# Adaptive-norm transformer block: the feed-forward products, final sum and store of a tile placed in the following slot

### What is the reference?

```python
# x: (8, 1024, 512), float32
mod = (_silu(L0_c) @ L0_wmod).reshape(8, 6, 1, -1)
sa, ca, ga, sb, cb, gb = (mod[:, 0], mod[:, 1], mod[:, 2], mod[:, 3], mod[:, 4], mod[:, 5])
...                                    # ga, gb: magnitude at least 0.25
h = _layernorm(x) * (1 + ca) + sa
x = x + ga * attn(h)                   # 16 heads: 128-wide window, compressed blocks, 2 selected blocks,
                                       # mixed by three gates, then @ Wo + bo
h = _layernorm(x) * (1 + cb) + sb
x = x + gb * ffn(h)
return x

def ffn(x):
    base_out = x @ base_W.T + base_b
    shared_out = (x @ shared_A.T) @ shared_B.T
    gate = softmax(x @ router_W.T + router_b)          # 6 experts, the best 2 kept and normalised
    routed_out = sum_e sparse_w[e] * ((x @ routed_A[e].T) @ routed_B[e].T)
    return base_out + shared_out + routed_out
```

### Which lines change?

The units F and ZT of a slot, and the final sum and the store, now belong to the tile before the one whose Y, H2T and Z the slot does. The first loop slot of element 0 only moves the semaphores on for them; `last` makes F and ZT twice, the second time as F2 and ZT2. The residual x1 becomes a ring of two buffers, the final sum goes to a buffer of its own (t1), and the load of xc waits for a router step instead of the store. The order of units in the banks and the order of calls on PE, ACT, POOL and DVE are written anew in every kind of slot, the heads too. The arithmetic is unchanged.

```diff
-SLOT_ORDER = [("Y", 1), ("Q", 0), ("K", 1), ("QT", 0), ("G", 0), ("H2T", 0), ("Z", 0), ("KT", 1),
-              ("F", 0), ("ZT", 1), ("V", 1), ("HT", 0)]
+SLOT_ORDER = [("F", 0), ("ZT", 1), ("Y", 1), ("Q", 0), ("K", 1), ("QT", 0), ("G", 0), ("H2T", 0),
+              ("Z", 0), ("V", 1), ("KT", 0), ("HT", 0)]
...
-        x1 = sb("x1", [P, D])
+        t1 = sb("t1", [P, D])
+        x1 = sb("x1", [P, 2, D])
...
                 if T > 1:
-                    sp.wait_ge(d_out, 16 * T)
+                    sp.wait_ge(r_ok, R_STEPS * (T - 2) + 2)
                 sp.dma_start(xc[:, t % 2, :], x[b, t * P:(t + 1) * P, :]).then_inc(d_xc[t % 2], 16)
...
             # PE, a loop slot
                 cs_scores(b, s)
+                feed(seg, b, t, [0, 1, 2, 3])
+                feed_low(seg, b, t, [0])
+                window_scores(b, s, 0)
+                transpose_z(seg, b, t)
+                feed_low(seg, b, t, [1, 2, 3])
                 output(seg, b, t, [0])
-                window_scores(b, s, 0)
+                feed_up(seg, b, t)
                 output(seg, b, t, [1, 2, 3])
                 output_low(seg, b, t, [0, 1, 2, 3])
                 project(seg, b, t, "Q", 0, [0, 1, 2, 3])
                 window_scores(b, s, 1)
-                project(seg, b, t, "K", 1, [0, 1])
+                project(seg, b, t, "K", 1, [0, 1, 2])
                 transpose_rot(seg, b, t, Ta, "QT", ra, 1)
+                project(seg, b, t, "K", 1, [3])
                 transpose_window(b, s, 0)
                 gate_logits(seg, b, t, [0, 1, 2, 3])
-                project(seg, b, t, "K", 1, [2, 3])
                 transpose_h2(seg, b, t)
                 window_values(b, s, 0)
                 transpose_window(b, s, 1)
                 transpose_cs(b, s, 0)
                 lora_down(seg, b, t)
+                project(seg, b, t, "V", 2, [0])
                 cs_values(b, s, 0)
                 window_values(b, s, 1)
                 transpose_cs(b, s, 1)
+                transpose_window(b, s, 2)
                 transpose_rot(seg, b, t, Ta, "KT", kr, 2)
-                feed(seg, b, t, [0, 1])
-                transpose_window(b, s, 2)
-                feed(seg, b, t, [2, 3])
-                feed_low(seg, b, t, [0, 1, 2])
-                transpose_z(seg, b, t)
-                feed_low(seg, b, t, [3])
-                transpose_window(b, s, 3)
-                feed_up(seg, b, t)
-                project(seg, b, t, "V", 2, [0, 1])
+                project(seg, b, t, "V", 2, [1, 2])
                 transpose_cs(b, s, 2)
                 transpose_h(seg, b, t + 1, Ta + 1)
-                project(seg, b, t, "V", 2, [2, 3])
+                transpose_window(b, s, 3)
                 transpose_cs(b, s, 3)
+                project(seg, b, t, "V", 2, [3])
...
             # PE, a slot of the last element
                 cs_scores(b, s)
-                output(seg, b, t, [0, 1])
+                output(seg, b, t, [0])
+                feed(seg, b, t, [0])
                 window_scores(b, s, 0)
-                output(seg, b, t, [2, 3])
+                output(seg, b, t, [1, 2, 3])
                 output_low(seg, b, t, [0, 1, 2, 3])
+                transpose_z(seg, b, t)
+                feed(seg, b, t, [1, 2, 3])
                 window_scores(b, s, 1)
                 transpose_window(b, s, 0)
                 transpose_h2(seg, b, t)
+                window_values(b, s, 0)
+                feed_low(seg, b, t, [0, 1, 2, 3])
+                transpose_window(b, s, 1)
+                feed_up(seg, b, t)
                 lora_down(seg, b, t)
-                feed(seg, b, t, [0, 1, 2])
...
             # DVE, a loop slot
                 cs_mask(b, s)
                 cs_max(b, s)
                 window_max(b, s, 0)
+                final(seg, b, t)
                 residual(seg, b, t)
                 window_weights(b, s, 0)
                 rope(seg, b, t, "Q")
                 window_max(b, s, 1)
                 cs_factor(b, s)
-                ln_scale(x1[:], mvc, vec, xc[:, t % 2, :], lnc, lncp, NT * b + t)
+                ln_scale(x1[:, t % 2, :], mvc, vec, xc[:, t % 2, :], lnc, lncp, NT * b + t)
                 gates_soft(seg, b, t, Ta, 0)
                 split_probs(b, s, 0)
+                window_weights(b, s, 1)
                 rope(seg, b, t, "K")
                 split_probs(b, s, 1)
+                ln_a(seg, b, s - 1, Ta + 1, s)
+                split_probs(b, s, 2)
                 router(seg, b, t, 0)
-                window_weights(b, s, 1)
                 sum_q(seg, b, t, Ta)
+                split_probs(b, s, 3)
+                gates_soft(seg, b, t, Ta, 1)
                 router(seg, b, t, 1)
-                split_probs(b, s, 2)
-                ln_a(seg, b, s - 1, Ta + 1, s)
-                final(seg, b, t)
-                gates_soft(seg, b, t, Ta, 1)
-                split_probs(b, s, 3)
                 sum_keys(Ta, t)
...
             # PE, last
+                transpose_z(seg, b, t)
                 output(seg, b, t, [0, 1, 2, 3])
                 output_low(seg, b, t, [0, 1, 2, 3])
+                feed(seg, b, t, [0, 1, 2, 3])
+                feed_low(seg, b, t, [0, 1, 2, 3])
+                feed_up(seg, b, t)
                 transpose_h2(seg, b, t)
                 lora_down(seg, b, t)
-                feed(seg, b, t, [0, 1, 2, 3])
...
+                feed(seg, b, t + 1, [0, 1, 2, 3])
+                feed_low(seg, b, t + 1, [0, 1])
+                transpose_z(seg, b, t + 1)
+                feed_low(seg, b, t + 1, [2, 3])
+                feed_up(seg, b, t + 1)
```

More of the change, by code:

```diff
@@ L422, in load_gates @@
                     sp.wait_ge(xb_ok, NT * b + 1)
+                    load_gate(b, 2)
+                    sp.wait_ge(*m_done_at("loop", b - 1, "Y", NT - 1))
+                    load_gate(b, 0)
                 else:
                     sp.wait_ge(d_scr, 16 * 3)
[L425 to L428, removed]
+                    for i in (2, 0, 1):
+                        load_gate(b, i)
             def load_out():
@@ L474, in batch @@
                         load_xc(NT * b + s, b, s)
+                    if s == 2 and b:
+                        sp.wait_ge(*m_done_at("loop" if a else "epi", b, "F", 0))
+                        load_gate(b, 1)
                 if a:
@@ L762, in transpose_z @@
                 pe_.transpose(ps[0:NZ + 1, 0:P], zr[:, :], ident).then_inc(full, 1)
             def feed(seg, b, t, chunks=range(NC)):
-                ps, _ = m_target(seg, b, "F", t)
+                name, c = "F" if t < NT else "F2", NT * b + t - 1
+                ps, _ = m_target(seg, b, name, t)
                 if chunks[0] == 0:
[L768 to L774, removed]
+                    pe_.wait_ge(*m_free_at(seg, b, name, t))
@@ L776, in feed_low @@
+                if c < 0:
+                    return
+                if chunks[0] == 0:
+                    pe_.wait_ge(h2hi_ok, c + 2)
+                for k in chunks:
+                    if c == 0:
+                        pe_.wait_ge(wflo_ok, k + 2)
+                    pe_.matmul(ps[:], h2_hi[:, k, :], wbt_hi[:, k, :], start=(k == 0), stop=False)
+                    pe_.matmul(ps[:], h2_hi[:, k, :], wbt_lo[:, k, :], start=False, stop=False)
             def feed_low(seg, b, t, chunks=range(NC)):
-                ps, _ = m_target(seg, b, "F", t)
+                name, c = "F" if t < NT else "F2", NT * b + t - 1
@@ L779, in feed_low @@
+                ps, _ = m_target(seg, b, name, t)
+                if c < 0:
+                    return
                 if chunks[0] == 0:
-                    pe_.wait_ge(h2lo_ok, NT * b + t + 2)
-                for c in chunks:
-                    pe_.matmul(ps[:], h2_lo[:, c, :], wbt_hi[:, c, :], start=False, stop=False)
+                    pe_.wait_ge(h2lo_ok, c + 2)
+                for k in chunks:
+                    pe_.matmul(ps[:], h2_lo[:, k, :], wbt_hi[:, k, :], start=False, stop=False)
@@ L784, in feed_up @@
             def feed_up(seg, b, t):
-                ps, full = m_target(seg, b, "F", t)
-                pe_.wait_ge(*m_done_at(seg, b, "ZT", t))
-                if t == 0 and b == 0:
+                name, z, c = ("F", "ZT", NT * b + t - 1) if t < NT else ("F2", "ZT2", NT * b + t - 1)
+                ps, full = m_target(seg, b, name, t)
+                pe_.wait_ge(*m_done_at(seg, b, z, t))
+                if c < 0:
+                    pe_.sem_inc(full, 1)
+                    return
+                if c == 0:
@@ L795, in first_slot @@
                 Ta = NT * ba + t
+                feed(seg, b, t, [0, 1])
                 window_scores(b, 1, 0)
-                project(seg, b, t, "Q", 0, [0, 1, 2])
-                project(seg, b, t, "K", 1, [0])
+                transpose_z(seg, b, t)
+                feed(seg, b, t, [2, 3])
+                project(seg, b, t, "Q", 0, [0, 1])
+                feed_low(seg, b, t, [0, 1, 2, 3])
+                project(seg, b, t, "Q", 0, [2])
```

(70 more changed lines are left out.)

374 lines of the change are left out of this document (184 added, 190 removed).

### Where does the old version spend its time?

The page is one execution under the profiler, slowest core; times in us unless marked ns, Lnnn a source line. Parts: engine busy times, 40 slices in busy tenths (PEclk is TensorE's granted clock), DMA queues, the critical chain, the costliest instruction groups (busy, mean ns, idle before and its releaser), DMA issues.

```text
span 2227.3 us, 49222 instructions
## 1 busy us (share of the span) xinstructions
PE 2023.9 (91%) x18028; PEld 1465.2 (66%) x18028; DVE 1793.5 (81%) x4806; ACT 1327.9 (60%) x4658; POOL 878.8 (39%) x843
## 2 busy tenths in 40 slices
PE   6988999899999999989999999999999999987876
PEld 3656667666676766667666666766766676665554
DVE  4668888878987888878897788878898788886775
ACT  2346666556665666655666566655666566655654
POOL 1534444334442444334443344434444344432232
PEclk9999999999999999989999999999999999997888
DMA  6210100101011010110001001010001100010000
GB/s 215 63 44 20 30 25 29 44 25 30 20 34 44 20 30 25 33 40 25 25 25 53 15 30 30 30 39 25 29 20 34 44 25 25 29 32 23 20 20 20
DMA packets 43537, 77.56 MB, mean 35 GB/s; under 512 B 7314, under 2 KB 7314, under 8 KB 43299
## 3 DMA queue, kind: packets, MB, share of 16 engines
q1 hardware_dynamic: 32034, 56.85, 8.9%
q10 hardware_dynamic: 11264, 17.57, 2.1%
HBM read 53.38 MB, written 16.83 MB: 32 GB/s over the span
## 4 chain that ended last, share of the span: by engine, by line
PE 51%; DVE 34%; ACT 6%; issue 5%; POOL 2%; DMA 1%; SPq 1%; DVEq 0%; ACTq 0%; POOLq 0%
DVE ps_s L1791 6%; PE ps_o L685 5%; PE ps_t L660 5%; DVE wmax L1796 4%; PE ps_o L715 4%; PE ps_m L558 3%; PE ps_m L560 3%; PE ps_m L559 3%; PE ps_s L679 3%; PE ps_m L755 3%; PE ps_m L773 3%; PE ps_m L774 3%; PE ps_m L782 3%; PE ps_s L636 3%; PE ps_m L790 2%
## 5 line engine op out<-in xcount | busy, mean ns | idle before, releaser
L1182 ACT ACTIVATE pw<-ps_s,wmax 128x128 f32<-128x128 f32 x1024 | 359.3, 380 | 229.6 <-DVE wmax L1796 227.8
L558 PE MATMUL ps_m<-w_hi,h_hi 128*128 128x512 f32 x768 | 340.8, 444 | 8.6 <-DVE h_lo L1927 4.8
L1192 ACT ACTIVATE pw<-pw,wden 128x128 f32<-128x128 f32 x1024 | 313.7, 400 | 30.5 <-DVE wden L1806 30.5
L560 PE MATMUL ps_m<-w_hi,h_lo 128*128 128x512 f32 x768 | 303.2, 395 | 0.0
L559 PE MATMUL ps_m<-w_lo,h_hi 128*128 128x512 f32 x768 | 302.4, 394 | 0.0
L1182 ACT ACTIVATION_READ_ACCUMULATOR pw<-ps_s,wmax 128x1 f32 x1024 | 225.5, 220 | 0.0
L1817 DVE COPY_PREDICATED pT<-keep_prev,ps_t 128x512 f32<-128x512 uint32 x224 | 166.0, 741 | 68.9 <-PE ps_t L660 68.4
L1478 POOL TENSOR_TENSOR css<-css,cden 128x256 f32<-128x256 f32 (+7 forms) x128 | 123.1, 982 | 207.0 <-DVE cden L1856 207.0
L558 PEld LDWEIGHTS ps_m<-w_hi,h_hi 128*128 128x128 f32 x768 | 145.3, 189 | 71.7 <-issue 44.3
L1819 DVE COPY_PREDICATED pT<-keep_own,ps_t 128x512 f32<-128x512 uint32 x256 | 185.3, 724 | 1.0 <-issue 0.3
L685 PE MATMUL ps_o<-pT,v_s 128*32 128x128 f32 x3840 | 168.3, 283 | 13.8 <-DVE pT L1817 8.9
(11 more groups left out here) (213 smaller groups left out, 4791.4 us busy)
## 6 DMA issues: line engine op xcount, KB each, us to landing
xa<-x_in SPq DMA_DIRECT2D x65, 256.0 KB, 2.7
xc<-x_in SPq DMA_DIRECT2D x64, 256.0 KB, 2.7
out<-xc ACTq DMA_DIRECT2D x64, 256.0 KB, 2.0
gbc<-gate_rows SPq DMA_DIRECT2D x24, 256.0 KB, 3.4
pw<-wmod_in SPq DMA_DIRECT2D x3, 1024.0 KB, 8.2
pT<-wmod_in SPq DMA_DIRECT2D x3, 1024.0 KB, 7.2
qT<-wqkv_in SPq DMA_DIRECT2D x2, 1024.0 KB, 13.6
cv_two<-csv SPq DMA_DIRECT2D x16, 128.0 KB, 3.1
```

Source lines behind the costliest of these rows:

```text
L558: pe_.matmul(ps[:], h_hi[:, c, :], w_hi[:, col, c, :], start=(c == 0), stop=False)
L560: mm = pe_.matmul(ps[:], h_lo[:, c, :], w_hi[:, col, c, :], start=False, stop=(c == NC - 1))
L1182: ins = act.activation(pw[:, hw, :], ps_w[:, j, i, 1, :], ACT.Exp, bias=wmax[:, hw:hw + 1], accum_out=wden[:, 0, hw:hw + 1])
L1192: act.activation(pw[:, hw, :], pw[:, hw, :], ACT.Copy, scale=wden[:, 2, hw:hw + 1]).then_inc(wn_ok, 1)
```

### How fast was the old version?

| What | Value |
|---|---|
| Median of 3 runs (range) | 2219.99 us (2219.48 to 2226.52) |
| Profiled execution: its own time, its span | 2229.21 us, 2227.3 us |
| Busy PE, DVE, ACT, POOL | 91%, 81%, 60%, 39% of the span |
| Mean granted TensorE clock | 0.967 |
| Chain that ended last | PE 51%, DVE 34%, ACT 6%, issue 5%, POOL 2% |
| One matmul of the base product (L773), 32 of them from 2000 us on: lowest, median, highest | 392, 628, 776 ns |
| DMA | mean 35 GB/s, DMA share near 0.1 after the first 100 us |

### Faster or slower?

The kernel now needs 5.0% less time.

The changed kernel takes 2111.12 us (median of 4 runs, 2108.72 to 2115.09) against 2222.97 us of the kernel before, measured with it: a ratio of 0.9499, 95% interval 0.9474 to 0.9523.

The account below looks back on a forecast made before the run. The prediction took PE to bound the loop and the chain through scores, exponentials and norm to bound the last element. It took 20 us (loop) and 15 us (last element) off 2220 us: 2185 us, range 2148 to 2228 us.

Parts of the forecast that it names:

- PE bounds the loop: Loop: PE is busy for 235.5 of 250 us at clock 0.98, so the change can only save idle time there.
- the waits of 19.3 us for the bank of V and 18.2 us for rotated Q: Loop, 400 to 2100 us: PE's waits at the first output product and before rotated Q's transpose; both should mostly go.
- half of the 37 us: Loop: of 37 us of removed waits, 20 us counted as saved, since DVE is busy and its chains keep their length.
- 100 us as the most that the loop could gain: Loop: every matmul stays, so only idle time can be saved, about 6% of some 1700 us.
- the last element is bound by the chain: Last element: the chain through scores, exponentials and norm binds, not PE, busy 75 of 100 us at clock 0.83.
- 39 us of waits: Last element: waits of 19.6, 13.5 and 5.8 us for exponentials, transposed norm and norm, filled by feed-forward work; 15 us saved.
- the wait for the values of an element's first tile: First tile of an element: PE's wait of 13.9 us, met by other work at best in part, counted as nothing.
- the way to the other side: Slots: later output product makes DVE delay PE by 0.3 us in 63 slots, 2240 us; slower by over 0.3%: chance 0.15.

### Why was the prediction wrong in size, and the step that failed?

The main cause of the 112 us is the new order of calls on all four engines and of the units in the banks; the move as it is placed here is by itself a loss. With the move alone the kernel took 2378.5 us, 7% more than before; with the move and all new orders it took 2111.1 us. In a middle slot of the loop the former arrangement took 31.5 us, the move alone 34.4 us, the move with the new orders of the slots 31.1 us, and the changed kernel 30.8 us. Slot 7, turn and first slot together took 104.2 us an element before and 104.6 us in the kernel with the move and new orders in the slots only, and the new orders brought it to 96.3 us; the last element went from 234 to 243 us with the move and to 201 us with the new orders.

How far the new orders need the move is shown in part only. In the middle slots the traces say what the move permits: to route late. Before, the feed-forward product of a tile had to end in its own slot, so the router stood ahead of the next tile's norm on DVE, and its exponential ahead of the second window weights on ACT. In the changed kernel's trace, DVE scales the next tile first and writes the routed row last:

```profile
1023.88 0.55 DVE L1797 TENSOR_SCALAR xa<-xa,mva,vea 128x512 f32<-128x512 f32 x1 [0.66 <-POOL vea L1517]
...
1030.60 0.26 DVE L1980 TENSOR_TENSOR zr<-zs,ro 128x96 f32<-128x96 f32 x1
```

The next slot's first scores began on PE at 1029.95 us, so the router ends 0.9 us after its slot is over; no arrangement in which that slot's own feed-forward product needs it can do so. Medians over 35 middle slots agree. With the old products in front, the first output product starts 5.3 us into the slot instead of 1.8 us and the small product 21.4 instead of 18.5 us, with the move alone and in the changed kernel alike. With the move alone the routed row is then done at 26.0 us and the next tile's norm at 29.5 us (before: 23.1 and 26.6 us); in the changed kernel the norm is done at 25.0 us. No run changes the router's place alone in all lists, and in turns, first slots and the last element, where most of the gain lies, all orders were changed together. Nor was the kernel before given new orders in all its lists without the move, so what part of the 112 us that would bring is open.

The parts are needed together: V put back behind the transposed K cost the changed kernel 70 us (2181.6 us); the move with PE's new order but the former lists of the other engines stayed at 2367.9 us, and the new lists of these in the slots brought it to 2241.9 us; the norm put ahead of the router on DVE and POOL but not on ACT made the 2367.9 us 2444.3 us, 8 us of it more idle time of PE in the loop and 60 us more busy time at a lower clock. One call of DVE moved back by 2.7 us, the second window weights, changed nothing (2115.2 us), so not every detail of the order counts.

The prediction, point by point:

- It held that PE bounds the loop, that the waits of 19.3 us for the bank of V and 18.2 us for rotated Q mostly go, and that half of the 37 us is kept, 20 us. This is the step that failed. Both waits went, but the loop gained 88 us, and the waits were not where the gain came from. The move alone also took away the first of them and the kernel lost 159 us; and two chunks of K put earlier in the kernel before, one of them ahead of the rotated Q, took away 32 us of waits and lost 34 us, as the time at 1.2 GHz in the loop rose from 61 to 137 us. A wait in PE's list was taken as time that can be had. It is where a chain through DVE and ACT reaches PE, and it went on to the next such place: the transpose of the second norm, behind the removed waits, started 15.8 us into the slot with them and 15.7 us without. The right question was which work of DVE and ACT no longer has to be done in the slot.
- It took 100 us as the most that the loop could gain, all of it idle time at clock 0.98. The 88 us lie below that, but only 52 were idle time; PE's busy time fell by 36 us at the same 15709 matmuls. Part is the clock: half-rate time (at 1.2 instead of 2.4 GHz) in the loop fell from 61 to 44 us by the granted clock's record, at most 9 us. For the rest, a stop can cost more than the idle time that is shown. In the kernel before, ahead of the transpose of rotated Q:

```profile
1029.79 0.39 PE L559 MATMUL ps_m<-w_lo,h_hi 128*128 128x512 f32 x1
1030.02 0.40 PE L560 MATMUL ps_m<-w_hi,h_lo 128*128 128x512 f32 x1
1030.74 0.63 PE L569 MATMUL ps_m<-cst,ra 128*128 128x128 f32 x4 [0.33 <-POOL ra L1462]
```

  In a run the next matmul starts 0.23 us after the last; here it starts 0.72 us after it. The stop costs 0.49 us, and 0.33 us of it is shown as idle. That this explains all of the busy time's fall was not tested. The Trainium skill, TensorE: Matmul & The Clock Gate, Part 2, says that the drain of one matmul overlaps the fill of the next in a stream, and that a single one cannot hide it; its formula gives about 216 ns from one matmul of 512 columns to the next, and this trace shows 0.23 us.
- It held that the last element is bound by the chain, that old work fills 39 us of waits and that DVE keeps a part: 15 us. The element gained 33 us. Of the 39 us of waits 7 us are left, but others came, and idle time fell by 14 us; busy time fell by 19 us. The term left out is the clock: it was read as 0.83 and given no price, and half-rate time fell from 75 to 16 us (2 x 0.16 x 234 and 2 x 0.04 x 201). With fifteen useless products a slot in the kernel before, and nothing else changed, half-rate time there fell to 38 us, this stretch became 13 us shorter and the kernel took 2202.5 us. With the move and the former order the last element took 243 to 247 us, so it is the new order that brings the 201 us; how much of this it does through the clock was not taken apart.
- It held that the wait for the values of an element's first tile counts for nothing. Its 13.9 us are gone in the changed kernel: 9.8 us in the loop, 1.4 us an element and so at most a part of the 8 us that turn and first slot gained there, and 4.1 us in the last element. Which of the many new places does it was not taken apart.
- As the way to the other side it named that the output product and the norm come 5 us later in the slot, and that DVE then delays what PE needs by 0.3 us in each slot, 2240 us in all. This is what the move alone did, with other sizes: the output product came 3.6 us later, the small product and the norm 2.9 us, and the middle slot grew by 2.9 us, ten times what was named.

### What carries over to other kernels?

Moving a dependent piece of work into the next round of a pipeline need not pay by itself: put at the front of the round it takes filler from where it stood and starts the chain later, and here that cost 7%. It paid when every engine's list was then set anew, with the work that gained slack last everywhere and the work that the next round waits for first; one list left behind undid it. When pricing a change from a list of waits, ask for each wait which chain it ends, and test one order at a time only together with the lists that feed it. When a variant is slower at the same matmuls, look at the granted clock before explaining it by waits: in two of the runs here waits were mostly passed on, and the loss came with the clock.

### What did the runs show of the hardware?

In the dense loop of the kernel before, TensorE went to half clock at 1019.3 us, after it had done small matmuls and then waited for no more than 0.66 us:

```profile
1017.36 1.11 PE L636 MATMUL ps_s<-csk,qT 32*128 32x48 f32 x32
1019.12 0.62 PE L729 MATMUL ps_m<-wo_hi,aT_hi 128*128 128x512 f32 x1 [0.66 <-ACT v_s L1149]
1019.54 0.63 PE L730 MATMUL ps_m<-wo_lo,aT_hi 128*128 128x512 f32 x1
1020.10 2.09 PE L647 MATMUL ps_s<-kT,qT 32*128 32x256 f32 x16
```

The two products start 0.42 us apart instead of 0.23 us, and the sixteen scores take 2.09 us instead of 1.15 us: half clock, 1.2 instead of 2.4 GHz. This does not follow each time: 32 of the 35 middle slots have the same matmuls and no time at half rate. Nor does it need a wait: in the changed kernel the clock fell at 923.0 us, after small matmuls (block values, scores of 32 columns, a product of 3 columns) with no idle time over 0.12 us between 907 and 923 us, and the four transposes that follow took 1.06 instead of 0.60 us. Over the span the clock of 0.967 means about 147 us at half rate before (2 x 0.033 x 2227), and 0.982 about 76 us after. The Trainium skill, TensorE: Matmul & The Clock Gate, Part 1, calls the throttled state the default, which activity releases; the filled last element, faster for useless work, agrees with that. The order of the same matmuls moves the clock too: with two chunks of K put earlier, and a wait of 1 us in place of two of 0.5 and 0.25 us in each slot, the loop's granted clock was 0.96 instead of 0.98, and the kernel took 34 us more while its middle slots wholly at full clock took 31.5 us as before.
